# Expert layers of a hybrid network: keys stacked by halves, result rows written by GpSimd, the exponential's table loaded after the copy of the maxima

## The edit

It touches the expert layers in four places. The keys' units are made half by half (first 512 tokens of both chunks, then the others) instead of chunk by chunk, and `stack_k` issues 24 transfers of half the size instead of 12: of each half the eight high ones in an order that alternates between two partition groups of `ks`, after a hold on the high parts of that half, and then the four low ones. The result rows are written by a DMA that GpSimd issues right behind its second norm; SyncE no longer holds on `y_ready` for them. GpSimd, at the first norm of a leaf, waits for its writes as before, but not in the first leaf. ScalarE's load of the Exp table comes behind `keep_maximum(0, s, 0)`.

```diff
             def stack_k(seg):
-                hold(sp, khi_ready, (seg + 1) * KU, held_sp)
-                hold(sp, klo_ready, (seg + 1) * KU, held_sp)
-                for a in range(H // 2):
-                    for k, part in enumerate((khi, klo, khi)):
-                        sp.dma_start(ks[DH * k:DH * (k + 1), 2 * a:2 * a + 2].bitcast(F32), part[DH * a:DH * (a + 1)].bitcast(F32))\
+                for half in range(HALVES):
+                    keys = slice(half * BANK, (half + 1) * BANK)
+                    hold(sp, khi_ready, seg * KU + CC * (half + 1), held_sp)
+                    for k, a in K_ORDER:
+                        if (k, a) == K_ORDER[K_HIGH]:
+                            hold(sp, klo_ready, seg * KU + CC * (half + 1), held_sp)
+                        part = klo if k == 1 else khi
+                        sp.dma_start(ks[DH * k:DH * (k + 1), 2 * a:2 * a + 2, keys].bitcast(F32), part[DH * a:DH * (a + 1), :, keys].bitcast(F32))\
                             .then_inc(ks_in, 16)
...
+        K_ORDER = ((0, 0), (2, 2), (0, 1), (2, 3), (0, 2), (2, 0), (0, 3), (2, 1), (1, 0), (1, 2), (1, 1), (1, 3))
+        K_HIGH = 2 * H // 2
...
# SyncE, leaf
-                write_last(s, last)
...
-                for j in range(c - 1):
-                    hold(sp, y_ready, s + j + 2, held_sp)
-                    write_rows(e * (B * N) + (b * N + j * QB), c - 1 - j)
-                sp.reg_mov(last_row, e * (B * N) + (b * N + (c - 1) * QB))
...
# GpSimd
+            def write_rows(i, row, slot):
+                hold(pool, y_ready, i + 2, held_pool)
+                pool.dma_start(slots_dram[bass.ds(row, QB), :].rearrange("(t p) c -> p t c", p=P), x1[:, slot]).then_inc(ys_out, 16)
...
             def last_second_norm(s, last):
                 with pool.If(s > 0):
                     second_norm(last, 0)
+                    write_rows(last, pool.snap(last_row, min_val=0, max_val=SLOTS - QB), 0)
...
                 for j in range(c - 1):
                     second_norm(s + j, c - 1 - j)
+                    write_rows(s + j, e * (B * N) + (b * N + j * QB), c - 1 - j)
+                pool.reg_mov(last_row, e * (B * N) + (b * N + (c - 1) * QB))
...
# ScalarE, VectorE (keep_k_low) and TensorE (prepare): order of the four units
-                    k, h = i // HALVES, i % HALVES
+                    h, k = i // CC, i % CC
...
             def leaf(e, b, c, w, s, last):
+                keep_maximum(0, s, 0)
                 load_table(ACT.Exp)
-                keep_maximum(0, s, 0)
```

More of the change, by code:

```diff
@@ L1099, in expert_layers @@
         SCALE = float(DH) ** -0.5
-        STACK = 3 * H // 2 * 16
+        STACK, STACK_K = 3 * H // 2 * 16, HALVES * 3 * H // 2 * 16
+        K_ORDER = ((0, 0), (2, 2), (0, 1), (2, 3), (0, 2), (2, 0), (0, 3), (2, 1), (1, 0), (1, 2), (1, 1), (1, 3))
+        K_HIGH = 2 * H // 2
         CP = TPB // 2
@@ L1120, in _ @@
                     v.wait_ge(sem, 1)
-                v.memset(rs2[:, :], 0.0).then_inc(ys_out, 16)
         block = ctx.enter_context(nc.Block())
@@ L1159, in stack_k @@
             def stack_k(seg):
-                hold(sp, khi_ready, (seg + 1) * KU, held_sp)
-                hold(sp, klo_ready, (seg + 1) * KU, held_sp)
-                for a in range(H // 2):
-                    for k, part in enumerate((khi, klo, khi)):
-                        sp.dma_start(ks[DH * k:DH * (k + 1), 2 * a:2 * a + 2].bitcast(F32), part[DH * a:DH * (a + 1)].bitcast(F32))\
-                            .then_inc(ks_in, 16)
[L1167 to L1173, removed]
+                for half in range(HALVES):
[6 more added lines that the diff above has]
+                        sp.dma_start(ks[DH * k:DH * (k + 1), 2 * a:2 * a + 2, keys].bitcast(F32), part[DH * a:DH * (a + 1), :, keys].bitcast(F32))\
+                            .then_inc(ks_in, 16)
             def leaf(e, b, c, w, s, last):
@@ L1221, in _ @@
             after = sp.alloc_register("sp_next_expert")
-            last_row = sp.alloc_register("sp_last_row")
-            sp.reg_mov(last_row, 0)
             kv_weights(0)
@@ L1226, in _ @@
             s, last = segments.run(prepare_first, leaf)
-            write_last(s, last)
-            hold(sp, ys_out, 16 * s + 16, held_sp)
+            hold(sp, ys_out, 16 * s, held_sp)
         @block.gpsimd
@@ L1251, in first_norm @@
                 if j == 0:
-                    hold(pool, ys_out, 16 * s + 16, held_pool)
+                    with pool.If(s > 0):
+                        hold(pool, ys_out, 16 * s, held_pool)
                 hold(pool, mv1_ready, QT * (s + j + 1), held_pool)
@@ L1292, in prepare_first @@
                 add_bias(0, 0)
+            last_row = pool.alloc_register("pool_last_row")
+            pool.reg_mov(last_row, 0)
             s, last = Segments(pool, "pool", counts).run(prepare_first, leaf)
@@ L1711, in prepare @@
                 for i in range(KU):
-                    o, h = i // HALVES, i % HALVES
+                    h, o = i // CC, i % CC
                     for k in range(CC):
@@ L1748, in waits_first @@
                         pe.wait_ge(qlo_ready, CC * (s + 1))
-                        pe.wait_ge(ks_in, (seg + 1) * STACK)
+                        pe.wait_ge(ks_in, (seg + 1) * STACK_K)
                         pe.wait_ge(qs_in[0], (s + 1) * STACK // G)
```

## The program it belongs to

```python
def _expert(x, Wqkv, bqkv, Wo, bo, g1, be1, W1, bf1, W2, bf2, g2, be2):
    q, k, v = jnp.split(x @ Wqkv.T + bqkv, 3, axis=-1)
    q, k, v = (to_heads(q), to_heads(k), to_heads(v))      # 8 heads of 32
    attn = jax.nn.softmax(jnp.einsum('bhqd,bhkd->bhqk', q * scale, k), axis=-1)
    ctx = jnp.einsum('bhqk,bhkd->bhqd', attn, v).transpose(0, 2, 1, 3).reshape(b, s, d)
    x = _layernorm(x + ctx @ Wo.T + bo, g1, be1)
    h = jax.nn.gelu(x @ W1.T + bf1, approximate=False)
    h = jax.nn.gelu(h @ W2.T + bf2, approximate=False)
    return _layernorm(x + h, g2, be2)
...
eo = jax.vmap(_expert, in_axes=(None,) + (0,) * 12)(x, Wqkv, ...)
return jnp.einsum('ebsd,bse->bsd', eo, gated)      # gated is zero but for two experts
```

## The kernel as it stood

| what | before |
|---|---|
| median of 3 runs | 2610.51 us (2603.51 to 2624.81) |
| the profiled execution | 2605.87 us, its span 2604.1 us |
| granted TensorE clock, mean | 0.854 |
| TensorE matmul busy | 2071.2 us (80%) |
| VectorE busy | 1162.7 us (45%) |
| ScalarE busy | 764.4 us (29%) |
| GpSimd busy | 583.4 us (22%) |
| `ks` from `khi`, `klo` | 136 and 68 transfers of 256 KB, 5.0 us from issue to landing |
| `qs` from `qhi`, `qlo` | 192 and 96 transfers of 64 KB, 2.0 us |
| result rows to `slots` | 23 transfers of 256 KB by SyncE, 2.2 us |

### One profiled run, no edit

The page is one execution under the profiler, slowest core; times in us unless marked ns, Lnnn a source line. Parts: engine busy times, 40 slices in busy tenths (PEclk is TensorE's granted clock), DMA queues, the critical chain, the costliest instruction groups (busy, mean ns, idle before and its releaser), DMA issues. The chain is left out here.

```text
span 2604.1 us, 35226 instructions
## 1 busy us (share of the span) xinstructions
PE 2071.2 (80%) x12042; PEld 1346.2 (52%) x12043; DVE 1162.7 (45%) x2086; ACT 764.4 (29%) x1438; POOL 583.4 (22%) x584
## 2 busy tenths in 40 slices
PE   7996763388979979989987987888798888782868
PEld 4543333145555745655565665555556556561653
DVE  4435673244355344443635334363455244325553
ACT  1212210032344244323433332243343332230302
POOL 0000302112133133312323222132233122125000
PEclk9996885687999989889989887799898887776889
DMA  7000001323320302233230223323103404433000
GB/s 307 1 0 28 0 5 38 101 58 76 80 70 10 80 27 62 66 76 70 73 76 26 53 75 80 85 57 76 27 13 72 118 14 98 92 76 94 5 10 32
DMA packets 79765, 156.80 MB, mean 60 GB/s; under 512 B 17216, under 2 KB 52832, under 8 KB 70880
## 3 DMA queue, kind: packets, MB, share of 16 engines
q1 hardware_dynamic: 76384, 144.86, 21.9%
q0 software_dynamic: 3072, 8.39, 1.0%
HBM read 51.75 MB, written 29.10 MB: 31 GB/s over the span
## 5 line engine op out<-in xcount | busy, mean ns | idle before, releaser
L1334 DVE TENSOR_REDUCE moe_mx<-moe_banks 128x1 f32<-128x1024 f32 x348 | 416.0, 1219 | 384.7 <-PE moe_banks L1556 356.8
L1466 ACT ACTIVATE moe_prob<-moe_banks 128x512 f32<-128x512 f32 (+1 forms) x736 | 374.4, 531 | 360.2 <-PE moe_banks L1579 344.3
L1556 PE MATMUL moe_banks<-moe_ks,moe_qs 96*128 96x512 f32 x696 | 302.2, 522 | 114.5 <-DMA moe_qs<-moe_qlo 94.2
L1579 PE MATMUL moe_banks<-moe_qs,moe_ks 98*128 98x256 f32 (+1 forms) x1472 | 338.6, 336 | 64.1 <-ACT moe_prob L1466 38.9
L1579 PEld LDWEIGHTS moe_banks<-moe_qs,moe_ks 98*128 98x128 f32 x1472 | 263.4, 220 | 199.9 <-ACT moe_prob L1466 100.6
L1267 POOL TENSOR_TENSOR moe_acc<-moe_prob 128x512 f32<-128x512 f32 (+1 forms) x184 | 202.8, 1125 | 622.5 <-ACT moe_prob L1466 622.5
L1556 PEld LDWEIGHTS moe_banks<-moe_ks,moe_qs 96*128 96x128 f32 x696 | 133.0, 222 | 212.1 <-DMA moe_qs<-moe_qlo 87.9
L1589 PE MATMUL moe_banks<-moe_prob,moe_val 128*32 128x256 f32 (+1 forms) x2944 | 236.3, 398 | 1.2
L1714 PE MATMUL moe_banks<-experts_xt,moe_wkv 128*128 128x512 f32 x272 | 133.9, 628 | 66.0 <-DMA moe_bv<-in_moe_bv 66.0
L1525 PE MATMUL moe_banks<-moe_w,moe_ht 128*128 128x256 f32 x624 | 177.7, 417 | 0.0
L1363 DVE SCALAR_TENSOR_TENSOR moe_klo<-moe_banks,moe_bk,moe_khi 128x512 fp32r<-128x512 f32 x68 | 51.0, 751 | 259.9 <-ACT moe_khi L1472 259.5
(11 more groups left out here) (369 smaller groups left out, 2600.6 us busy)
## 6 DMA issues: line engine op xcount, KB each, us to landing
moe_ks<-moe_khi SPq DMA_DIRECT2D x136, 256.0 KB, 5.0
moe_ks<-moe_klo SPq DMA_DIRECT2D x68, 256.0 KB, 5.0
slots<-early_zeros SPq DMA_DIRECT2D x16, 1024.0 KB, 24.9
moe_w<-in_moe_w SPq DMA_DIRECT2D x16, 1024.0 KB, 6.2
moe_qs<-moe_qhi SPq DMA_DIRECT2D x192, 64.0 KB, 2.0
moe_xq<-slots SPq DMA_DIRECT2D x24, 256.0 KB, 2.8
moe_qs<-moe_qlo SPq DMA_DIRECT2D x96, 64.0 KB, 2.0
slots<-moe_x SPq DMA_DIRECT2D x23, 256.0 KB, 2.2
```

Source lines behind the costliest of these rows:

```text
L1334: v.tensor_reduce(mx[:, h % 2, t:t + 1], ps[:, 2 * t:2 * t + 2, :].rearrange("p a n -> p (a n)"), AX, ALU.max)\
L1466: a.activation(prob[:, i % 2, x, :, 0:w * P], ps[:, 4 + x % 2, :].rearrange("p (c n) -> p c n", n=QB)[:, :, 0:w * P], ACT.Exp, scale=SCALE ...
L1556: mm = pe.matmul(ps[:, 2 * t + a, :], qs[0:KR, j % 2, h, t * P:(t + 1) * P], ks[0:KR, h, a * BANK:(a + 1) * BANK], start=True, stop=True)
L1579: mm = pe.matmul(ps[:, 4 + x % 2, c * QB:c * QB + w * P], ks[:, HG * g + x, (2 * i + c) * P:(2 * i + c + 1) * P], qs[:, j % 2, HG * g + x, ...
```

## Timing with the edit

New time over old: 0.9646, so faster.

The changed kernel takes 2525.55 us (median of 4 runs, 2513.0 to 2537.41) against 2616.03 us before (median of 4). The ratio is 0.9646 with a 95% interval of 0.9600 to 0.9692: about 3.5%, some 92 us, faster (90.5 us between the medians). The profiled executions, one of each kernel, have spans of 2511.4 and 2604.1 us, 92.7 us apart. The one of the changed kernel is the fastest of its four.

The account below looks back on a forecast made before the run. TensorE sets the experts' pace and waits for transfers SyncE issues in order. Taking 60 us from the stacks and 30 from the rows, less returning waits, it counted 60 us net: 2550 us, between 2500 and 2600.

Parts of the forecast that it names:

- The main cause: First scores of a segment: TensorE's waits for the stacks, 94.2 us in 17, shrink by 3.5 us each, 60 us.
- The rate of the transfers: Key stacking: same bytes at the same rate, 24 issues of about 0.6 us, ending 4.5 us earlier.
- The strongest rival: Key stacking: half-size transfers still hold SyncE about 1.1 us, scores slip 6 us in 16 segments, 2675 us; slower chance 0.06.
- The writes: Second block's rows: without SyncE's holds for second norms the load follows the stacks; 30 of 44.8 us go.
- The load of the Exp table: Behind the copies TensorE waited for: 1.28 us moves, but then delays the exponentials; taken as nothing.
- the 30 us to be given back: Expert layers: some of the 90 us returns as waits for VectorE's maxima and the first norm, leaving 60 us net.

## Review

### Why the prediction was right, and where it was not

**The main cause: the key stack starts earlier.** The prediction said that TensorE's wait for the stacks at the first scores (94.2 us in 17 waits) would shrink by 60 us, since the copies of half of the keys can begin about 6 us sooner. Shown: with the keys' half of the change alone that wait is 37.6 us and the kernel 66.9 us faster (ratio 0.9744). With the same 24 half-size transfers, held back until all of the keys are ready, it is 117.9 us and the kernel 20.6 us slower than before. So about 67 of the 92 us come from the head start, and none from the shorter pieces and their order. In the changed kernel the wait fell by 54.8 us, to 39.4.

**The rate of the transfers.** It was said that the same bytes would go at the same rate, in 24 issues of about 0.6 us, where twelve took 13.8 us, so that the last would be out 4.5 us earlier. The median issue is 0.6 us, as said. But in the same segment of the changed kernel it is 16.6 us from the first key issue to the end of the last, and with the head start taken away 16.1 us from the first key issue to the first query issue. From the second high part of the keys to the first query issue it was 19.8 us before (1016.94 to 1036.78) and is 17.0 us after (987.65 to 1004.60): 2.9 us are gained there, not 4.5. It was enough, because TensorE had waited only 2.73 us in that segment. Over all 17 waits, six of 2.7 to 3.3 us went whole and the eleven of 5.0 to 12.8 us lost 1.7 to 4.9 us each. That is 3.2 us for each on average, where the prediction took 3.5, less than its own 4.5.

**The strongest rival** was that a half-size transfer would hold SyncE about as long as a whole one, 1.1 us, and that the kernel would be slower. It does not: 0.60 against 1.25 us in the median.

**The writes.** It was said that 30 of the 44.8 us of waits for the second block's rows would go, once SyncE no longer stands at GpSimd's second norm ahead of the load. With the result rows' writes moved to GpSimd alone the kernel is 26.4 us faster (ratio 0.9899), and the wait falls to 5.3 us. The mechanism is the one named: at the leaf of the longest wait the load is issued at 905.37 us instead of 926.22. GpSimd's 23 issues, 0.81 us each in the median, put no wait for GpSimd on TensorE.

**The load of the Exp table** was counted as nothing, and moving it alone gave nothing (ratio 0.9997). The reason given, a delay for the exponentials, is not what the waits show: that wait went from 38.9 to 38.0 us. In half of the leaves the load still ran ahead of the copy, and the 7.7 us that TensorE no longer waited for copies came back as 8.7 us for VectorE's maxima.

**The step that failed: the 30 us to be given back.** The prediction cut its 90 us of removed waits to 60, for waits that would return at VectorE's maxima and at the first norm. The removed waits were 92.6 us (54.8 and 37.8), near the 90. What returned was less, and elsewhere: 13.1 us at VectorE's copy of the turned rows. No wait for the first norm shows. The maxima did take 6.3 us more, but not for want of the removed waits: with the keys' half alone they took 19.6 us, with the writes alone 19.0, with the table load moved alone 28.8, against 20.1 before. So the growth goes with the table load, as do the 7.0 us less for ScalarE's copies, and the two cancel.

**The term that was left out: the clock.** TensorE's own matmuls behind the wait became shorter. The granted clock in one second layer, before (first) and after:

```profile
core 0: us, PE busy (x), PEclk, DMA share, GB/s
1042.90:1054.20 11.30, 11.29 (x44) 0.85 0.48 92
```

```profile
core 0: us, PE busy (x), PEclk, DMA share, GB/s
1010.50:1020.30 9.80, 9.80 (x46) 1.00 0.58 97
```

Before, the stretch comes right behind the wait of 2.73 us, is granted 0.85 of full speed and takes 11.3 us; after, with no wait ahead of it, it is granted 1.00, the 2.4 GHz level throughout, and takes 9.8 us. The Trainium skill, "TensorE: Matmul & The Clock Gate", section "What's actually happening", says that the throttled state is the default and that activity releases it; the trace agrees, with 0.85 behind the wait and 1.00 without it. A short wait does not always have this price: in the changed kernel the second layer behind a wait of 2.15 us was granted 1.00, and one behind 2.04 us 0.85.

The runs part the same way. In the two whose waits for the stacks are 38 to 39 us (the keys' half alone and the whole change), the second layer takes 162.6 and 163.5 us and the scores 287.7 and 293.2. In the four where they are 94 to 118 us (before, the held-back transfers, the writes alone, the table load alone), the second layer takes 175.3 to 177.7 us and the scores 302.2 to 306.8. Over all its matmuls TensorE is busy 2055.4 and 2057.6 us in the first two and 2071.2 to 2100.1 in the four. These are single executions, and the clock differs between executions of one kernel too (0.843 to 0.856 in the 14 of the kernel before), so the size of this gain is known only roughly.

The account of the two profiled executions is then as follows. Waits of 92.6 us went and 13.1 us returned; the pair of waits that goes with the table load gave 0.7 us, and all other idle time grew by 1.1. That makes the 79.1 us by which TensorE's idle time shrank (532.9 to 453.8). With 13.6 us less busy time it is 92.7 us. The prediction's 60 lacked the 13.6 of the clock and gave back some 17 too many. The predicted time of 2550 us was 24 us too long for this reason. By their ratios the three parts alone add up to 66.9 + 26.4 + 0.8, 94 us, where the whole change gave about 92: within the intervals, they add.

### What to carry to other kernels

When the engine that sets the pace waits for a staging copy, start the copy on the part of its input that is ready first. Cutting it up is a small cost (about 2 us for each stack here), paid for by the head start, and does not pay without it. In a queue that runs in order, look at what a load stands behind: a store that waits for a late result belongs on the queue of the engine that makes that result. And removing a wait of TensorE can be worth more than the wait's length where the rows show its granted clock low behind it.

### What the runs showed of the hardware that was not expected

- Copies from SBUF to SBUF held SyncE, in the median, 1.25 us for each 256 KB and 0.60 us for each 128 KB, which comes to 210 and 218 GB/s. The first of a row of large ones took only 0.53 us. The 64 KB copies of the queries also took 0.59 us each, so below 128 KB the issue no longer got shorter.
- On entering a new leaf, with the writes by GpSimd, VectorE stood 7.31 us and ScalarE 6.77 us with nothing in the profile that they waited for. SyncE, with no hold between, issued its first load 7.2 us after its last transfer of the leaf before. At this leaf of the kernel before, TensorE's 16.30 us wait for the rows hid it. At another of its leaves VectorE already stood 8.25 us. The cause stays open.
- Putting ScalarE's explicit load of a table behind a copy left half of the loads ahead of it: in 8 of 16 leaves a load of 1283 ns stood at the copy's own line.
